# Product one's first joint part as a register loop on TensorE, with the low terms' signal standing for the columns too

**Profiler page.** One profiled execution on the slowest core, in us unless ns is written; L12 is line 12 of the kernel. 1 busy time (PEld: TensorE's weight loads), 2 busy tenths in 40 slices (PEclk: granted clock), 3 DMA queues, 4 the chain that ended last, 5 costly groups with the idle time before them and its releaser, 6 DMA issues.

```text
span 251.5 us, 2898 instructions
## 1 busy us (share of the span) xinstructions
PE 193.5 (77%) x874; PEld 87.0 (35%) x874; DVE 143.3 (57%) x351; ACT 81.9 (33%) x130; POOL 95.5 (38%) x107
## 2 busy tenths in 40 slices
PE   0017999999990599006999999969578999999990
PEld 0002444444440144002574533424224444444440
DVE  7955667679995995004710007859575444499323
ACT  2008445457729844000003140130023222156213
POOL 3677778777787778770002004700010000000000
PEclk9999999999998589755868999999999999999999
DMA  4985897989489853000002000731117500024112
GB/s 148 342 295 169 288 304 189 340 295 310 119 276 318 292 206 132 0 0 0 0 3 83 0 0 0 264 128 42 42 43 245 200 0 3 0 83 164 70 58 66
DMA packets 16791, 34.69 MB, mean 138 GB/s; under 512 B 5316, under 2 KB 5442, under 8 KB 16778
## 3 DMA queue, kind: packets, MB, share of 16 engines
q1 hardware_dynamic: 13242, 30.74, 35.5%
q0 software_dynamic: 3536, 3.79, 5.2%
HBM read 25.66 MB, written 8.86 MB: 137 GB/s over the span
## 4 chain that ended last, share of the span: by engine, by line
PE 38%; POOL 32%; issue 12%; DVE 11%; DMA 3%; ACT 1%; DVEq 1%; POOLq 0%
POOL kept L419 32%; PE ps L598 18%; PE ps L609 11%; PE ps L684 3%; PE ps L664 2%; PE ps L719 2%; DMA work<-v_rows 1%; DMA kept<-in_adj_t,at_idx 1%; DMA v_rows<-work 1%; PE ps L681 1%; PE ps L694 1%; ACT xs L587 1%; DVE work L991 0%; DVE m_new L993 0%; DVE work L972 0%
## 5 line engine op out<-in xcount | busy, mean ns | idle before, releaser
L419 POOL DMA_INDIRECT kept<-in_adj_t,at_idx x79 | 81.7, 1034 | 28.5 <-issue 23.8
L598 PE MATMUL ps<-terms,at 128*128 128x512 f16 x264 | 60.9, 390 | 3.2 <-ACT at L492 2.3
L609 PE MATMUL ps<-terms,at 128*128 128x512 f16 x220 | 48.0, 379 | 0.3 <-ACT u L497 0.3
L598 PE MATMUL ps<-terms,bm 128*128 128x512 f16 x110 | 31.6, 460 | 9.2 <-DVE terms L836 9.2
L598 PEld LDWEIGHTS ps<-terms,at 128*128 128x128 f16 x264 | 26.2, 100 | 36.3 <-issue 3.1
L609 PEld LDWEIGHTS ps<-terms,at 128*128 x220 | 21.4, 98 | 26.5 <-issue 0.7
L609 PE MATMUL ps<-terms,bm 128*128 128x512 f16 x132 | 29.3, 380 | 0.0
L551 ACT ACTIVATE u<-ps 128x512 f32<-128x512 f32 x11 | 6.0, 601 | 49.5 <-PE ps L598 36.8
L598 PEld LDWEIGHTS ps<-terms,bm 128*128 128x128 f16 x110 | 12.4, 114 | 27.6 <-issue 19.6
L609 PEld LDWEIGHTS ps<-terms,bm 128*128 128x128 f16 x132 | 12.8, 98 | 16.4 <-issue 1.7
L1117 DVE TENSOR_TENSOR u<-u,ps 128x512 f32<-128x512 f32 x11 | 7.5, 687 | 14.5 <-PE ps L719 14.5
(11 more groups left out here) (223 smaller groups left out, 215.1 us busy)
## 6 DMA issues: line engine op xcount, KB each, us to landing
stage<-in_adj_t SPq DMA_DIRECT2D x10, 677.0 KB, 7.1
stage<-in_adj SPq DMA_DIRECT2D x10, 677.0 KB, 4.9
u_rows<-u SPq DMA_DIRECT2D x10, 257.5 KB
x_rows<-xs SPq DMA_DIRECT2D x10, 256.0 KB
xs<-x_rows SPq DMA_DIRECT2D x10, 256.0 KB
out<-xs SPq DMA_DIRECT2D x10, 256.0 KB
xs<-in_x SPq DMA_DIRECT2D x2, 768.0 KB, 4.6
kept<-in_adj_t,at_idx POOLq DMA_INDIRECT x79
```

What stands on the lines that cost most here:

```text
L419: pool.indirect_dma_start(out=kept[:, c:c + 1], out_offset=None, in_=adj_flat, in_offset=bass.IndirectOffsetOnAxis(ap=at_idx[:, c:c + 1], ...
L598: m = pe.matmul(ps[:, i, :], matrix[:, k, i * P:(i + 1) * P], terms[:, s, k, :], start=first and s == 0, stop=last and s == 1)
L609: m = pe.matmul(ps[:, bass.ds(bank_of(i), 1), :].rearrange("p o d -> p (o d)"), matrix[:, k, bass.ts(i, P)], terms[:, s, k, :], start=(k = ...
```

**Old kernel.**

| | us |
|---|---|
| median of 3 runs | 251.88 |
| lowest, highest | 251.25, 253.96 |
| the profiled execution's own time | 252.98 |
| its span | 251.5 |
| PE busy | 193.5 (77%) |
| DVE busy | 143.3 (57%) |
| POOL busy | 95.5 (38%) |
| ACT busy | 81.9 (33%) |
| chain of waits by line | POOL kept L419 32%; PE ps L598 18%; PE ps L609 11% |

**Computes.**

```python
def layer0(x, adj, pairs, Wq, bq, Wk, bk):
    sub, obj = pairs[:, 0], pairs[:, 1]
    q = (x[sub] @ Wq.T + bq).reshape(-1, 8, 64)
    k = (x[obj] @ Wk.T + bk).reshape(-1, 8, 64)
    att = ((q * k).sum(-1) / 8).T
    scores = zeros((8, n, n)).at[:, sub, obj].set(att)
    scores = where(adj == 0, -inf, scores)
    scores = scores.at[:, di, di].set(1e-7)
    return softmax(scores, axis=2).mean(axis=0) @ x

def layer1(x, adj):
    A = (adj + adj.T) * 0.5 + eye(n)
    dinv = A.sum(axis=1) ** -0.5
    return adj @ (dinv[:, None] * A * dinv[None, :]) @ x

x = layernorm(x + layer0(...))
out = layernorm(x + layer1(x, adj))
```

**Patch.** The 11 unrolled steps of product one's joint part become step 0, a loop over k = 1 to 9 with the block and both terms addressed by the loop's register, and step 10. TensorE waits on one signal a step, `x_lo`. So that it stands for the columns too, VectorE waits for the cast of block k (its own or ScalarE's) before it computes the low term of step k.

```diff
--- before.py
+++ after.py
@@ -626,9 +626,21 @@
             pe.matmul(ps[:, 7, P:P + 2], ones[0:1, :], peak_i[0:1, 2:4].bitcast(f32), start=True, stop=True).then_inc(scale_row, 1)
 
 
-            for k in range(C):
-                pe.wait_ge(at_odd if k % 2 else at_even, k // 2 + 1)
-                together_step(k, k == 0, k == C - 1, lambda i: None, lambda k: pe.wait_ge(x_lo, k + 1), at, ax_done)
+            def joint_step(k, first, last):
+
+                pe.wait_ge(x_lo, k + 1)
+                for i in GROUP_A:
+                    for s in range(2):
+                        m = pe.matmul(ps[:, i, :], at[:, bass.ds(k, 1), i * P:(i + 1) * P].rearrange("p o n -> p (o n)"),
+                                      terms[:, s, bass.ds(k, 1), :].rearrange("p o d -> p (o d)"),
+                                      start=first and s == 0, stop=last and s == 1)
+                    if last:
+                        m.then_inc(ax_done, 1)
+
+            joint_step(0, True, False)
+            with pe.Fori(1, C - 1) as k:
+                joint_step(k, False, False)
+            joint_step(C - 1, False, True)
 
             in_turn(6, 8, lambda i: None, lambda i: i, at, ax_done)
 
@@ -811,6 +823,10 @@
                     dve.tensor_scalar(at[:, k, 0:N], stg[:, k % STAGES, 0:N], 1.0, 0.0, ALU.mult, ALU.add,
                                       accum_out=col_a[:, k:k + 1]).then_inc(at_odd, 1)
                 dve.wait_ge(x_hi, k + 1)
+                if k % 2:
+                    dve.wait_ge(at_odd, k // 2 + 1)
+                else:
+                    dve.wait_ge(at_even, k // 2 + 1)
                 dve.scalar_tensor_tensor(terms[:, 1, k, :], xs[:, k, :], scale[:, 0:1], terms[:, 0, k, :],
                                          ALU.mult, ALU.subtract).then_inc(x_lo, 1)
             dve.wait_ge(consts, 6)
```

**After the run.** Change in run time: +0.5%.

The changed kernel has a median of 254.36 us (250.73 to 256.74) against 251.89 us for the kernel before (250.18 to 254.31). The ratio is 1.005, with a 95% interval of 1.0026 to 1.0074.

A forecast was written before the change was run, and what follows sets the result against it. The prediction took the gather on GpSimd, and the rank totals after it, to set the end: product one's 2 to 3 us delay adds none, leaving gather jitter. It gave 252.0 us, between 250.6 and 253.7.

The forecast's parts named there:

- the sum: End of product one: first matmul's shift plus loop turns make it 2 to 3 us later, none on the path to the end.
- A delay of product one below about 15 us is swallowed: Before the rank totals: the gather on GpSimd needs nothing of product one, so its delay below about 15 us is hidden.
- the 15.10 us of idle time that the forecast took: TensorE's idle time from 100.50 us, waiting for rank totals that follow from the gather; taken as product one's slack.
- The first matmul moves by 0.7 us: Step 0 of product one: low term waits for the columns' cast, moving the first matmul from 20.47 to about 21.2 us.
- Nine loop turns add 1 to 2 us: Product one's joint part: each turn costs 0.1 to 0.3 us, as existing loops leave room for; 1 to 2 us together.
- the 213 ns that the forecast set beside it: Per-matmul time against which existing register loops, at 218 and 220 ns, were taken to cost some 5 ns more.
- TensorE's sequencer cannot keep up, 262 us: Product one's loop: two register addresses double 108 matmuls' time, ending some 25 us later; 262 us; slower by over 1%: 0.06.
- Of that on the path to the end: none: After product one: of its 2 to 3 us later end, nothing reaches the kernel's end; only gather jitter, tenths of a microsecond.

**Why the prediction was right, and what it missed.**

The forecast was 252.0 us with a range of 250.6 to 253.7 us, within 1%. The ratio of 1.005 puts the changed kernel at 253.1 us, inside the range; its plain median, 254.36 us, lies above. What was forecast for product one held but for the price of the loop's turns, and the sum left out the one thing that the change does to the time. That this loss stays within 1% by the ratio is luck: nothing in the forecast bounds it, and a kernel with none of the change and the same collision lost 4.43 us.

**The main cause of the measured loss, half a per cent by the ratio and 2.47 us between the medians, is a collision far behind the change.** The loop leaves 36 matmuls in TensorE's code where 132 stood, and so moves in time the 16 KB packets in which, as it seems, this code arrives. One of them lands in the store of one 256 KB tile, `v_rows`, near 172 us. That store is on the path to the end, and it takes 3.5 to 4.2 us instead of 2.36. Two runs show that this is cause and not company. With the change in place and 76 one-column matmuls added in an idle stretch, the packet was out of the store, the store was at 2.36 us and the kernel at 252.86 us against 252.51 (ratio 1.0018, 0.998 to 1.0056). With nothing of the change, and 26 such matmuls in the kernel before, the packet was in the store, the store took 3.70 us and the kernel 256.00 us against 251.57. Each kernel was profiled once or twice, so how often the packet meets the store over all executions is not known; the changed kernel's own times run from 250.73 to 256.74 us.

**The store's delay is made larger by the clock.** TensorE waits for the tile to come back. In the traces with a gap of 1.09 to 2.87 us the 22 matmuls behind it took 4.91 us; in those with 3.91 to 4.62 us they took 5.99 to 6.60 us. In both profiles of the changed kernel the granted clock is 0.66 in the stretch from 180 to 185 us, where the kernel before has 1.00: part of the stretch ran at 1.2 instead of 2.4 GHz. So, in the changed kernel's two profiles, 1.2 to 1.8 us of store bring up to 1.7 us of matmuls along. How much of both ends on the path differs from one execution to the next: in the profiled pair the changed kernel came to this place 1.5 us ahead, by where the clock rose, and ended 0.6 us behind.

**"A delay of product one below about 15 us is swallowed": right, and on the safe side.** With 46 matmuls of 10.09 us put in front of the joint part's rest the time was 251.55 us, that of before, and TensorE still idled 12.18 us before the rank totals. With 116 matmuls, 25.30 us, the slack was used up: the rank totals came at 119.67 us instead of 115.76, and the kernel took 256.45 us, of which the same collision took a share. So some 21 us were swallowed: to the 15.10 us of idle time that the forecast took, TensorE's wait before product two has to be added, 8.50 us in the changed kernel.

**"The first matmul moves by 0.7 us": right.** It moved by 0.55 us in the profile, and by 0.93 us with the waits alone, which left the time where it was (252.07 against 251.55 us, ratio 0.9984).

**"Nine loop turns add 1 to 2 us": mis-sized.** They measured nothing. In the changed kernel the matmuls start 215 to 217 ns apart across the turns, as they do unrolled. Its joint part took 31.57 us in one profile and 30.23 in another, against 30.97 before; the difference is how long the first matmuls ran at 0.43 us each. With a loop of four turns alone it took 30.89 us. The existing loops, 218 and 220 ns a matmul, had already said so, since that figure holds each loop's turns; the 213 ns that the forecast set beside it stand in no trace of this case.

**"TensorE's sequencer cannot keep up, 262 us": not so**: at 215 to 217 ns a matmul the looped ones are as fast as the unrolled ones.

**"Of that on the path to the end: none" is the step that failed.** The forecast followed the data and the waits, and by them it is true: the rank totals came at 115.76 us instead of 115.60. It took for granted that a change of the code in one stage leaves the later stages as they are, where the store of `v_rows` took 3.53 us in place of 2.36 and the 22 matmuls behind it 6.60 in place of 4.91. The rows for a doubt were in the page of before: six packets of queue 8, kind instruction, 0.10 MB, and a chain of waits with the store and the load of `v_rows` at 1% each.

On these packets the Trainium skill has a section, "Instruction fetch mechanics" in "Runtime: NRT & Kernel Launch": an engine's code arrives in blocks of 16 KiB through a DMA queue of its own, at a cost that it calls mostly hidden. The size agrees with the packets here. The cost was hidden for TensorE itself: in no trace of this case does TensorE stand idle right behind such a packet but for VectorE's results or the load of `v_rows`. It was not hidden for the store that shared the time with one of them.

What stays open: which DMA engine moves which packet does not stand in these traces. That the packet holds up the share of the store that goes through one of the core's 16 engines is an inference from three facts: the store is 64 packets of 4 KB, so that one engine's share is four; four lone packets follow the block; and the first of them starts as the packet of queue 8 ends, at 173.57 us in the first profile of the changed kernel, 174.95 in the second and 173.74 in the kernel before with 26 short matmuls. That the packets of queue 8 are TensorE's code is inferred: they moved when 20, 26 or 76 matmuls were added to TensorE's code and nothing else was.

**What to carry to other kernels.**

Before a difference of half a per cent is put down to an edit, look whether the store or load that it shows up in had an instruction packet beside it, and move that packet with a few idle matmuls: if the time comes back, the edit itself cost nothing. A transfer for which an engine on the path to the end waits pays for such a packet. It can pay twice: here TensorE kept its clock behind a gap of 2.87 us and lost it for a while behind one of 3.91 us, so that 1.2 us more of store came with 1.7 us more of matmuls. Halves of a change that each cost nothing do not prove that the whole costs nothing: the loop alone left 60 matmuls in the code and the whole change 36, and only the latter put a packet into the store.

**What the runs showed of the hardware that had not been expected.**

- A 16 KB instruction packet stretched a 256 KB store from 2.36 us to 3.53, 3.70, 3.73 and 4.17 us in the four traces in which it fell into it.
- Its place in time follows the length of TensorE's code: 26 one-column matmuls, 0.79 us of time in which TensorE was idle anyway, moved one from 188.9 to 172.5 us and so into the store.
- A register loop with two register addresses a matmul ran as fast as unrolled code: matmuls of 128x512 started 215 to 217 ns apart in both, also across the nine turns.
- One and the same kernel, the one before with 20 short matmuls more, ran at 250.5 to 252.5 us in three executions and at 255.0 to 257.7 us in nine. That the nine met the packet, and that TensorE's clock earlier on decides it, is an inference from one profile and was not shown.
